# Mamba-2 scan: decay matrix and y in PSUM, X for the states scaled on ScalarE, states accumulated over chunks on TensorE

### What does this kernel compute?

```python
A_cs = jnp.cumsum(A_dt, axis=-1)                      # per chunk of 128 tokens, 128 heads of 64
Lmat = jnp.exp(segsum(A_dt))
Gm = jnp.einsum('bclhn,bcshn->bclsh', Cc, Bc)
M = Gm * Lmat.transpose(0, 2, 3, 4, 1)
Y_diag = jnp.einsum('bclsh,bcshp->bclhp', M, X)
decay_states = jnp.exp(A_cs[..., -1:] - A_cs)
B_decay = Bc * decay_states.transpose(0, 2, 3, 1)[..., None]
states = jnp.einsum('bclhn,bclhp->bchpn', B_decay, X)
...
new_states = jnp.einsum('bzjh,bzhpn->bjhpn', decay_chunk, states)
prev_states = new_states[:, :-1]
sdo = jnp.exp(A_cs).transpose(0, 2, 3, 1)
Y_off = jnp.einsum('bclhn,bchpn->bclhp', Cc, prev_states) * sdo[..., None]
y = (Y_diag + Y_off).reshape(b, L, H, P) + D_res
xg = y.reshape(b, L, INTER) * jax.nn.silu(gate)
...                                                   # RMS norm in 8 groups
return normed @ out_proj_w.T
```

### What was edited?

The scan of the decays and y are kept in PSUM: the scan writes a bank LB, one head after the other, and D·hs and the gate are applied to YB in place. That frees the buffers Ld and y. Both multiplies of the decay matrix with G are on DVE; POOL loses one of them and the scaling of X. X is transposed into the gate's bank. The scaling of X is done by ACT, in twelve operations of 128x64 a tile, with factors from a table `to_end`; the table holds for each chunk c and each later end the decay from a token of c to the end of that chunk, and is made in the stage before by PE (transposes and small matmuls) and ACT. The carry over chunks becomes accumulation on PE: six products a tile instead of three, into YB, and one copy on ACT out of it. So YB serves for states, outputs and y, and the states of one tile wait until the square of the tile before has been read (`y_sq`).

```diff
-        m.Xd = sb("Xd", [P, 2, NC - 1, P], scope=scope)
+        m.Xd = sb("Xd", [P, 6, P], scope=scope)
+        m.to_end = sb("to_end", [P, 6, H], scope=scope)
...
-            m.Ld = sb("Ld", [P, 2, 2, T], scope=inner)
...
-            m.y = sb("y", [P, 2, T], scope=inner)
...
-HB, GB, XB, YB, OB = 0, 1, 2, 3, 4
+HB, GB, LB, YB, OB = 0, 1, 2, 3, 4
...
+PAIRS = [(0, 0), (0, 1), (0, 2), (1, 1), (1, 2), (2, 2)]
...
+        if i == 10:
+            pe.wait_ge(s.dtt_ready, b + 1)
+            pe.wait_ge(s.dt_dve, b * N_DT + 9)
+            for c in range(NC - 1):
+                mm = pe.transpose(m.ps[:, BC_DT, c * P:(c + 1) * P], m.dtx[:, 1, c * P:(c + 1) * P], m.ident)
+            mm.then_inc(s.decay_mm, 1)
...
+        if i in (12, 14):
+
+            pe.wait_ge(s.dt_act, b * N_DT_ACT + (8 if i == 12 else 9))
+            for k, (c, end) in enumerate(PAIRS[0:4] if i == 12 else PAIRS[4:6]):
+                for later in range(c, end + 1):
+                    mm = pe.matmul(m.ps[:, BC_DT, k * P:(k + 1) * P], (m.later if later == c else m.mean_w)[:, :],
+                                   m.adt_tok[:, later, :], start=later == c, stop=later == end)
+            mm.then_inc(s.decay_mm, 1)
...
+        if i == 11:
+            act.wait_ge(s.decay_mm, b * 3 + 1)
+            act.activation(m.adt_tok[:, :, :].rearrange("p c h -> p (c h)"), m.ps[:, BC_DT, 0:3 * P],
+                           ACT.Copy).then_inc(s.dt_act, 1)
...
+        if i == 13:
+            act.wait_ge(s.decay_mm, b * 3 + 2)
+            act.activation(m.to_end[:, 0:4, :].rearrange("p c h -> p (c h)"), m.ps[:, BC_DT, :], ACT.Exp,
+                           scale=float(HID)).then_inc(s.dt_act, 1)
...
 def scan_pe(pe, m, s, b):
     def transposes(o, k):
 
         pe.wait_ge(s.conv_ready, o.conv + o.k)
-        pe.wait_ge(s.s_ready, o.N * 3 + (3 * (o.k - 1) + 1))
+        pe.wait_ge(s.gate_ready, o.N + (o.k + 1))
+        if o.evict:
+            pe.wait_ge(s.sd_ready, o.J + 1)
         for c in range(NC):
-            mm = pe.transpose(m.ps[:, XB, c * P:(c + 1) * P], m.hs[:, k % 2, c * P:(c + 1) * P], m.ident)
+            mm = pe.transpose(m.ps[:, GB, c * P:(c + 1) * P], m.hs[:, k % 2, c * P:(c + 1) * P], m.ident)
         mm.then_inc(s.xt_mm, 1)
 
     def states(o, k):
@@ -855,22 +887,21 @@
         pe.wait_ge(s.xd_ready, o.N + (o.k + 1))
         if o.first and o.k == 1:
             pe.wait_ge(s.bt_copied, (b + 1) * G)
-        for c in range(NC - 1):
-            mm = pe.matmul(m.ps[:, XB, c * P:(c + 1) * P], m.Btok[:, k % NT, c, :], m.Xd[:, k % 2, c, :],
-                           start=True, stop=True)
+            pe.wait_ge(s.dt_act, (b + 1) * N_DT_ACT)
+        if o.old:
+            pe.wait_ge(s.y_sq, o.N + o.k)
+        for end in range(NC - 1):
+            for c in range(end + 1):
+                mm = pe.matmul(m.ps[:, YB, end * P:(end + 1) * P], m.Btok[:, k % NT, c, :],
+                               m.Xd[:, PAIRS.index((c, end)), :], start=c == 0, stop=c == end)
         mm.then_inc(s.st_mm, 1)
 
     def outputs(o, k):
 
         pe.wait_ge(s.x_ready, o.N + (o.k + 1))
-        pe.wait_ge(s.m_ready, o.N + (o.k + 1))
-        pe.wait_ge(s.m_second, o.N + (o.k + 1))
+        pe.wait_ge(s.m_ready, o.N * 2 + (2 * o.k + 1))
         pe.wait_ge(s.ce_ready, o.N + (o.k + 1))
-        pe.wait_ge(s.s_ready, o.N * 3 + (3 * o.k + 1))
-        if o.old:
-            pe.wait_ge(s.yd_ready, o.N + o.k)
-        else:
-            pe.wait_ge(s.dtt_ready, b + 1)
+        pe.wait_ge(s.s_ready, o.N + (o.k + 1))
         for c in range(NC):
             for r in range(2):
                 out = m.ps[r * HP:(r + 1) * HP, YB, c * P:(c + 1) * P]
@@ -883,22 +914,24 @@
...
-            out_tile(o, i - 2)
+            out_tile(o, i - 2, (0, 1))
         if o.ends:
             mean_squares(o)
+        if o.old:
+            out_tile(o, i - 2, (2, 3))
         if o.mid:
...
-    def post(o, k):
+    def decay_x(o, k, pairs):
+
+        if 0 in pairs:
+            act.wait_ge(s.x_ready, o.N + (o.k + 1))
+            if o.first and o.k == 1:
+                act.wait_ge(s.dt_act, (b + 1) * N_DT_ACT)
+        for n in pairs:
+            for r in range(2):
+                ins = act.activation(m.Xd[:, n, r * HP:(r + 1) * HP], m.Xk[:, PAIRS[n][0], r, :], ACT.Copy,
+                                     scale=head_param(m.to_end[:, n, :], o, k, r))
+        if len(PAIRS) - 1 in pairs:
+            ins.then_inc(s.xd_ready, 1)
+
+    def states(o, k):
+
+        act.wait_ge(s.st_mm, o.N + (o.k + 1))
+        act.activation(m.Ss[:, :, :].rearrange("p c x -> p (c x)"), m.ps[:, YB, 0:LATER], ACT.Copy).then_inc(s.s_ready, 1)
+
+    def high(o, k):
+
+        act.wait_ge(s.y_ready, o.N + o.k)
+        act.activation(m.yh[:, k % 2, :], m.ps[:, YB, :], ACT.Copy, scale=tile_param(m, o, 6, k)).then_inc(s.y_hi, 1)
+
+    def square(o, k):
 
         t = k % NT
-        act.wait_ge(s.y_ready, o.N + o.k)
-        act.activation(m.yh[:, k % 2, :], m.y[:, k % 2, :], ACT.Copy, scale=tile_param(m, o, 6, k)).then_inc(s.y_hi, 1)
+        act.wait_ge(s.y_lo, o.N + o.k)
         if t == 0:
             act.wait_ge(s.ms_mm, o.J + 1)
         elif t >= 3:
             act.wait_ge(s.y_acc, o.J * (NT - 1) + (t - 1))
-        act.activation(m.yacc[:, :] if t == 0 else m.ysq[:, t % 2, :], m.y[:, k % 2, :], ACT.Square
+        act.activation(m.yacc[:, :] if t == 0 else m.ysq[:, t % 2, :], m.ps[:, YB, :], ACT.Square
                        ).then_inc(s.y_sq, 1)
 
     def step(o):
         i, first_tile = o.k, o.first and o.k == 0
+        if o.mid:
+            decay_x(o, i - 1, (0, 1))
         if o.old:
-            post(o, i - 2)
+            high(o, i - 2)
+        if o.mid:
+            decay_x(o, i - 1, (2, 3))
         if o.new:
             tap(o, i)
+        if o.mid:
+            decay_x(o, i - 1, (4, 5))
+        if o.old:
+            square(o, i - 2)
+        if o.new:
             if first_tile:
                 b_copy(act, m, s, b, 6)
             make_hi(act, m, s, o.at, hs_no(o) + RING)
             gate(o, i)
+        if o.mid:
+            states(o, i - 1)
+        if o.new:
             if first_tile:
                 b_copy(act, m, s, b, 7)
             make_hi(act, m, s, o.at, gate_no(o) + RING)
             silu(o, i)
-        if o.old:
-            make_hi(act, m, s, o.at, out_no(o) + RING)
         if o.ends:
             act.wait_ge(s.ms_mm, o.J + 2)
             act.wait_ge(s.rec_ready, o.J + 1)
             act.activation(m.sd4[:, :], m.ps[:, GB, 0:NC], ACT.Sqrt, bias=m.eps[:, 1:2],
                            scale=float(HID) / (INTER // NJ)).then_inc(s.sd_ready, 1)
+        if o.old:
+            make_hi(act, m, s, o.at, out_no(o) + RING)
 
     scan_steps(act, b, step)
...
 def scan_dve(dve, m, s, b):
+    def with_d(o, k):
+
+        dve.wait_ge(s.y_mm, o.N + o.k)
+        dve.scalar_tensor_tensor(m.ps[:, YB, :], m.hs[:, k % 2, :], tile_param(m, o, 5, k), m.ps[:, YB, :],
+                                 ALU.mult, ALU.add).then_inc(s.yd_ready, 1)
+
     def gated(o, k):
 
-        dve.wait_ge(s.y_mm, o.N + o.k)
-        if not (o.first and o.k < 4):
-            dve.wait_ge(s.y_hi, o.N + (o.k - 2))
-            dve.wait_ge(s.y_sq, o.N + (o.k - 2))
-        y = m.y[:, k % 2, :]
-        dve.scalar_tensor_tensor(y, m.hs[:, k % 2, :], tile_param(m, o, 5, k), m.ps[:, YB, :], ALU.mult, ALU.add
-                                 ).then_inc(s.yd_ready, 1)
         dve.wait_ge(s.yd_ready, o.N + o.k)
         dve.wait_ge(s.gate_ready, o.N + o.k)
-        dve.tensor_tensor(y, y, m.gate[:, k % 2, :], ALU.mult).then_inc(s.y_ready, 1)
+        dve.tensor_tensor(m.ps[:, YB, :], m.ps[:, YB, :], m.gate[:, k % 2, :], ALU.mult).then_inc(s.y_ready, 1)
 
     def inputs(o, k):
 
         dve.wait_ge(s.xt_mm, o.N + (o.k + 1))
-        if o.first and o.k == 1:
-            dve.wait_ge(s.dtt_ready, b + 1)
         n = (o.n0 + k) * 2
         dt = m.dtt[:, :, n:n + 2] if isinstance(n, int) else m.dtt[:, :, bass.ds(n, 2)]
-        dve.tensor_tensor(m.Xk[:, :, :, :], m.ps[:, XB, :].rearrange("p (c r d) -> p c r d", c=NC, r=2),
+        dve.tensor_tensor(m.Xk[:, :, :, :], m.ps[:, GB, :].rearrange("p (c r d) -> p c r d", c=NC, r=2),
                           dt.unsqueeze(3).to_broadcast([P, NC, 2, HP]), ALU.mult).then_inc(s.x_ready, 1)
 
     def decays(o, k, r):
 
         if r == 0:
             dve.wait_ge(s.el_loaded[k % 2], (o.half + (k // 2 + 1)) * 16)
-            if o.old:
-                dve.wait_ge(s.xd_ready, o.N + k)
-        ins = dve.tensor_tensor_scan(m.Ld[:, k % 2, r, :], m.eL[:, k % 2, r * T:(r + 1) * T], m.ident4[:, :], 0.0,
-                                     ALU.mult, ALU.add)
-        if r:
-            ins.then_inc(s.scanned, 1)
-
-    def decayed(o, k):
-
-        dve.wait_ge(s.scanned, o.N + (k + 2))
-        if o.first and k < G:
+        dve.wait_ge(s.m_ready, o.N * 2 + (2 * k + r + 1))
```

(138 more changed lines are left out.)

### What did one profiled run look like?

The page is one execution under the profiler, slowest core; times in us unless marked ns, Lnnn a source line. Parts: engine busy times, 40 slices in busy tenths (PEclk is TensorE's granted clock), DMA queues, the critical chain, the costliest instruction groups (busy, mean ns, idle before and its releaser), DMA issues.

```text
span 3105.5 us, 51057 instructions
## 1 busy us (share of the span) xinstructions
PE 2847.8 (92%) x15236; PEld 2214.4 (71%) x15236; DVE 2215.2 (71%) x3156; ACT 1270.3 (41%) x2238; POOL 1868.3 (60%) x1180
## 2 busy tenths in 40 slices
PE   6899999999989899898969999999999889998988
PEld 4777777777766777557757777777777667775576
DVE  5899999999964243653568999999999542435435
ACT  5443444444434422452363444444344344224433
POOL 2599999999940333003426999999999304330043
PEclk9999999999999999899989999999999899998999
DMA  2344444433424222005524443443444343220054
GB/s 92 138 135 140 145 134 133 152 132 133 148 88 118 85 75 81 14 0 165 154 59 143 146 139 135 145 137 132 149 137 133 94 114 82 77 81 7 0 180 128
DMA packets 163276, 347.67 MB, mean 112 GB/s; under 512 B 19792, under 2 KB 21456, under 8 KB 162512
## 3 DMA queue, kind: packets, MB, share of 16 engines
q1 hardware_dynamic: 156096, 334.57, 33.8%
q10 hardware_dynamic: 7056, 11.61, 1.1%
HBM read 343.09 MB, written 3.01 MB: 111 GB/s over the span
## 4 chain that ended last, share of the span: by engine, by line
PE 58%; DVE 18%; issue 14%; POOL 4%; ACT 4%; DMA 1%; ACTq 1%; DVEq 1%; POOLq 0%; SPq 0%
PE ps L337 10%; PE ps L339 10%; PE ps L338 10%; DVE hs L549 4%; PE ps L877 4%; PE ps L1591 3%; PE ps L1603 3%; PE ps L1266 2%; PE ps L882 2%; PE ps L1582 2%; PE ps L1267 2%; POOL w_lo L415 2%; DVE Ss L1070 2%; DVE y L1023 2%; DVE y L1019 2%
## 5 line engine op out<-in xcount | busy, mean ns | idle before, releaser
L415 POOL TENSOR_TENSOR w_lo<-raw,w_hi 128x512 fp32r<-128x512 f32 x576 | 907.8, 1583 | 973.1 <-ACT w_hi L408 972.7
L337 PE MATMUL ps<-xl,w_hi 128*128 128x512 f32 x1472 | 600.2, 408 | 50.3 <-DVE xl L502 26.4
L408 ACT ACTIVATE w_hi<-raw 128x512 fp32r<-128x512 f32 (+1 forms) x660 | 412.1, 626 | 423.8 <-PE ps L339 278.3
L338 PE MATMUL ps<-xh,w_lo 128*128 128x512 f32 x1472 | 583.2, 396 | 0.0
L339 PE MATMUL ps<-xh,w_hi 128*128 128x512 f32 x1472 | 582.4, 396 | 0.0
L1041 DVE TENSOR_TENSOR_SCAN Ld<-eL,ident 128x512 f32<-128x512 f32 x256 | 420.8, 1644 | 0.0
L337 PEld LDWEIGHTS ps<-xl,w_hi 128*128 128x128 f32 x1472 | 283.0, 192 | 113.3 <-issue 31.6
L339 PEld LDWEIGHTS ps<-xh,w_hi 128*128 128x128 f32 x1472 | 282.2, 192 | 62.2
L975 ACT ACTIVATE yh<-y,jp 128x512 fp32r<-128x512 f32 x128 | 92.8, 725 | 563.8 <-DVE y L1023 563.8
L338 PEld LDWEIGHTS ps<-xh,w_lo 128*128 128x128 f32 x1472 | 283.3, 192 | 55.5 <-issue 0.5
L549 DVE SCALAR_TENSOR_TENSOR hs<-ps,jp,hs 128x509 f32<-128x509 f32 (+2 forms) x384 | 285.7, 744 | 32.6 <-ACT hs L956 2.4
(11 more groups left out here) (232 smaller groups left out, 5438.5 us busy)
## 6 DMA issues: line engine op xcount, KB each, us to landing
raw<-in_wf SPq DMA_DIRECT2D x576, 256.0 KB, 4.0
eL<-step_decay SPq DMA_DIRECT2D x128, 512.0 KB, 4.2
eC<-chunk_decay SPq DMA_DIRECT2D x128, 384.0 KB, 4.3
raw<-in_wi SPq DMA_DIRECT2D x168, 256.0 KB, 2.7
q_scale<-in_q_scales SPq DMA_DIRECT2D x84, 256.0 KB, 3.4
xt<-in_x ACTq DMA_DIRECT2D x3, 1024.0 KB, 7.6
fx<-in_x ACTq DMA_DIRECT2D x2, 1024.0 KB, 4.8
out_x<-xo ACTq DMA_DIRECT2D x8, 256.0 KB, 2.5
```

Source lines behind the costliest of these rows:

```text
L337: pe.matmul(out, hi, xlo, start=first, stop=False)
L338: pe.matmul(out, lo, xhi, start=False, stop=False)
L408: act.activation(m.w_hi[:, n % RING, :], src, ACT.Copy).then_inc(s.hi_ready, 1)
L415: pool.tensor_tensor(m.w_lo[:, n % RING, :], src, m.w_hi[:, n % RING, :].bitcast(F32), ALU.subtract).then_inc(s.lo_ready, 1)
```

### How long did it take before?

| what | value |
|---|---|
| time, median of three | 3117.98 us (3115.9 to 3118.61) |
| the profiled execution | 3107.38 us, span 3105.5 us |
| busy in the span | PE 2847.8 us (92%), DVE 2215.2 (71%), POOL 1868.3 (60%), ACT 1270.3 (41%) |
| busy in 400 to 1000 us (nearly all of it scan) | PE 556.39, DVE 515.11, POOL 475.61, ACT 256.24 |
| busy in 160 to 400 us (scan alone) | PE 228.93, DVE 230.89, POOL 231.74, ACT 99.41 |
| spacing of two tiles in the scan (L1148, starts of 32 from 506.8 to 885.7 us) | 12.22 us |
| granted PE clock, 160 to 400 us | 0.99 |
| one of 128x512 on DVE: scan L1041, Mm L1051, yl L1057, y times gate L1023 | 1643, 1586, 1246, 1002 ns |
| Xk L1032 (DVE, out of PSUM), square L980 (ACT) | 677, 616 ns |
| POOL: Mm L1148, Xd L1128, Ce L1138, one low part L415 | 1730, 1718, 1834, 1740 ns |

### Did it help?

The kernel now needs 2.0% more time.

The changed kernel takes 3180.69 us (median of four, 3174.1 to 3183.65), the kernel before beside it 3118.18 us. The ratio is 1.0199, with a 95% interval of 1.018 to 1.0218: slower by 62.5 us.

A forecast was written before the change was run, and what follows sets the result against it. The prediction took PE to bound the scan: waits removed and products added cancel, a new 0.25 us wait times 128 gives 32 us, and the stages before add 7, so 39 us more: 3157 us, range 3085 to 3215.

The forecast's parts named there:

- waits taken away: PE in the scan: its waits for the carried states and Xd, called 0.85 us a tile, mostly go.
- three more products: PE in the scan: three more fp32 products a tile add about 0.85 us.
- wait for the square: Scan, shared YB: states of tile i-1 wait for the square of tile i-2; PE waits 0.25 us a tile (0.2 to 0.8).
- PE carries the scan, and its own work is about 11.4 us a tile: Scan, 12.22 us a tile: relief of DVE or POOL cannot bring the spacing below PE's own 11.4 us.
- The cancelling of the first two terms: Scan: PE waits removed and three added products, about 0.85 us each, cancel to 12.2 us a tile without any wait.
- The stage before the scan adds 7 us: Each stage before the scan: ten extra products and three transposes add about 7 us in all.
- The strongest way to the other side: Scan: square in time, products cheaper, all PE waits vanish; 0.2 us a tile saved, 3092 us; chance of faster 0.27.

### Why was the prediction right, and where its terms were off?

The prediction was 39 us slower, 3157 us in a range of 3085 to 3215; measured were 62.5 us slower, 3180.69 us.

The main cause, shown by experiment: PE's own work plus PE's waits make up the spacing of the 128 tiles of the scan, and the change puts more on this path than it takes off. Two things were added, of nearly equal size. The three further state products make an ordinary step 0.68 us longer: with them left out the kernel took 3108.76 us, 72 us less. The new wait of the states for the square, which ACT reaches only after twelve small scalings, adds another 0.67 to 0.70 us: with ACT's tap moved behind the square, and nothing else changed, it took 3120.68 us, 60 us less. 11.20 + 0.68 + 0.68 is the 12.56 us measured. What was taken off is PE's waits: 12.04 us became 11.20 with both additions removed.

The steps at the ends of a group of eight tiles are longer and hide part of each term, so the mean of a scan moves less than an ordinary step. The total follows the mean:

| term | predicted, us a tile | ordinary step | mean of a scan |
|---|---|---|---|
| waits taken away | -0.85 | -0.84 | -0.71 |
| three more products | +0.85 | +0.68 | +0.54 to 0.61 |
| wait for the square | +0.25 | +0.68 | +0.54 to 0.61 |
| sum | +0.25 | +0.52 | +0.44 |

The products and the wait are 1.15 us together in the mean (11.50 to 12.65); whichever is added first shows 0.54, the second 0.61.

- **"PE carries the scan, and its own work is about 11.4 us a tile": right.** With the three added products and half of the scalings left out an ordinary step takes 11.20 us, the same as in the kernel before where PE had nothing to wait for, and 11.50 on average with the longer steps at the ends of a group. The relief of DVE and POOL was worth 78 us (3118.57 to 3040.73), although in the changed kernel DVE is 297 us less busy than before and POOL 533: only the part that PE had waited for came back. In the two scans alone it was 90 us (1539.2 to 1449.0); outside of them this kernel's trace is 22 us longer than the one of the kernel before, 2 of it in the stages before the scans, the rest mostly in layer 1, whose code is the same. Why layer 1 differs isn't shown.
- **"The waits taken away are worth 0.85 us a tile" (0.69 us named in the trace, and an addition for smaller ones): right for an ordinary step, 0.84 us, a little too much for the mean**, which went from 12.21 to 11.50, 0.71 us.
- **"Three more fp32 products cost 0.85 us": too much.** They cost 0.68 us in an ordinary step. The present three had shown 0.94 us as a group, but that is up to the modelled end of the last matmul, and matmuls overlap: one shown as 0.39 us is followed by the next after 0.23. From the start of the group to the start of the next matmul it is 0.66 us for three and 1.33 for six. The true price of a pipelined group is read from start to start.
- **"The square comes too late, and PE waits 0.25 us": the mechanism was right, the size too small, and this is the term that failed most.** The prediction set ACT's and DVE's row, 6.3 to 6.9 us, against 6.1 us of PE's transposes and projections. The row came out as described, 6.59 us, with the twelve scalings at 2.9 us (0.24 us from one to the next, inside the estimate of 0.21 to 0.26). But PE's stretch is 5.97 us. The 6.1 us were taken in the kernel before from a step in which the states waited for POOL's Xd, which the chain doesn't name, since the modelled end of the last projection matmul covers it:

```profile
602.11 0.66 PE L850 MATMUL ps<-ident,hs 128*128 128x128 f32 x4
...
607.85 0.39 PE L339 MATMUL ps<-xh,w_hi 128*128 128x512 f32 x1
...
608.25 0.74 PEld L859 LDWEIGHTS ps<-Xd,Btok 128*128 128x128 f32 x6 [0.44 <-POOL Xd L1128]
```

The last projection matmul starts at 607.85, and without a wait the next start comes 0.23 us later; so PE was through at 608.08. 6.59 less 5.97 is 0.62 us. The prediction also took a value at the low end of its own 0.2 to 0.8. For the same reason the trace calls the new wait only 0.46 us: the states start 0.85 us after the start of the last projection matmul, where 0.23 us is the pitch without a wait, so 0.62 us are lost ahead of them, and some 0.05 more in the group itself (1.33 us against 1.28 with the tap moved).
- **"The cancelling of the first two terms": nearly right.** 0.84 us off against 0.68 on in an ordinary step, 0.71 against 0.54 to 0.61 in the mean. So the wait is about what the kernel is slower by: with the tap moved it is 3120.68 against 3118.57 us, no difference that can be told (ratio 1.0004, 0.9987 to 1.0021).
- **"The stage before the scan adds 7 us": right in order.** It is 5.7 us in the trace of the changed kernel, and 2.0 to 7.2 in those of its four edits, whose stage is the same, so it is known only to some us.
- **The strongest way to the other side (short scalings, cheap products and all of PE's waits gone, 3092 us) didn't come about**, because twelve scalings are not short enough. With half of them left out the kernel does come to 3099.54 us.

So the sum had the right sign and lay 24 us low (3157 against 3180.69). In the mean of a scan the smaller saving is 18 us of that (0.85 to 0.71, times 128), the cheaper products take back 31 to 40, and the longer wait adds 37 to 46. That the sum came out closer than its largest error is partly luck: the products were priced too high by nearly as much as the wait was too low.

The Trainium skill, Perfetto Trace Analysis, Optimizing Scalar/DVE Operations, says that an operation of ScalarE has a fixed cost, and that larger operations help a saturated engine. The trace agrees in kind: an ACT operation of 64 columns took 0.24 us of ACT's row (SBUF to SBUF) and one of 512 columns 0.57 (the high part, out of PSUM, from its start to the next), so an eighth of the data costs over two fifths of the time.

### What carries over to other kernels?

When a buffer is shared to save memory, write down the row of operations between its release and its next use, engine by engine in program order, and compare it with the work that the limiting engine has meanwhile; an unrelated operation in the middle of that row (here the tap) can cost its full length in an ordinary step, and moving it is nearly free. Look at the rarer steps too: here the one at the end of a group became longer by the move. Take the limiting engine's own work for that comparison from a step in which it doesn't wait. Relief of an engine that is busy but not limiting is worth only the waits that it causes, while work added to the limiting engine is paid in full. Take the price of a matmul group and of a wait on TensorE from start to start: the ends in the trace are modelled and run into the gap.

### What did the runs show of the hardware?

DVE's operations with both inputs in SBUF took longer when they began while POOL worked; those with an input in PSUM did not: the multiply with D took 732 to 748 ns in all 64 tiles of a scan of the kernel before, with POOL over 95% busy. In that kernel, DVE's gate multiply and scan beside a busy POOL, and then both begun while POOL was idle (630.94 to 632.64):

```profile
604.31 1.01 DVE L1023 TENSOR_TENSOR y<-y,gate 128x512 f32<-128x512 f32 x1
...
605.85 1.72 DVE L1041 TENSOR_TENSOR_SCAN Ld<-eL,ident 128x512 f32<-128x512 f32 x1
```

```profile
631.27 0.69 DVE L1023 TENSOR_TENSOR y<-y,gate 128x512 f32<-128x512 f32 x1
...
632.48 1.21 DVE L1041 TENSOR_TENSOR_SCAN Ld<-eL,ident 128x512 f32<-128x512 f32 x1
```

With its operand in PSUM the gate multiply took 689 ns on average where it had taken 1002, the low part of y 751 instead of 1246, the multiply with G 686 instead of 1586. The scan, whose inputs stay in SBUF, gained nothing from writing to PSUM: begun while POOL was idle it took 1.21 us into SBUF and 1.22 into PSUM, and on average 1643 and 1629 ns. Where a scan meets POOL's low part and Ce in the changed kernel, the scan and the Ce are both long, the Ce at 2.77 us against 1.82 before:

```profile
630.22 2.25 DVE L1104 TENSOR_TENSOR_SCAN ps<-eL,ident 128x512 f32<-128x512 f32 x1
```

```profile
631.33 2.77 POOL L1190 TENSOR_TENSOR Ce<-CT,eC 128x768 f32<-128x768 f32 x1
```

The Trainium skill, SBUF — State Buffer, SBUF: two separate sides, says that a DVE operation with two SBUF inputs and a GpSimd operation that reads SBUF exclude each other on a shared pair of ports. These durations agree in kind; whether the exclusion is complete they don't show. They also show that it is the inputs that count: the low part of y and the multiply with G got one input in PSUM, still write to SBUF, and then took 750 to 753 and 677 to 694 ns whatever POOL did, while the scan with only its output in PSUM did not.
